# Second block of a two-block attention kernel: maxima issued ahead of query blocks, other orders at its start and its end

**Profile.** One profiled execution on the slowest core, in us unless ns is written; L12 is line 12 of the kernel. 1 busy time (PEld: TensorE's weight loads), 2 busy tenths in 40 slices (PEclk: granted clock), 3 DMA queues, 4 the chain that ended last, 5 costly groups with the idle time before them and its releaser, 6 DMA issues.

```text
span 311.4 us, 6528 instructions; the slowest of 8 cores (304.6 to 311.4 us)
## 1 busy us (share of the span) xinstructions
PE 265.1 (85%) x2056; PEld 179.7 (58%) x2056; DVE 165.6 (53%) x465; ACT 166.0 (53%) x395; POOL 136.7 (44%) x340
## 2 busy tenths in 40 slices
PE   0096688999999999999898888989798999998986
PEld 0053455566666566565454568768666676665653
DVE  4424655576667766676673353434345655565222
ACT  8024356656656677666566522554247666674410
POOL 3466332255555666635543377005424555433000
PEclk9999889999999999999999999999969999998555
DMA  5924553434443333334320100002123223221000
GB/s 100 246 80 113 137 127 65 130 101 109 108 120 91 87 78 71 73 72 94 91 56 5 38 0 2 0 12 54 40 59 68 57 47 68 66 57 47 24 11 22
DMA packets 37186, 22.01 MB, mean 71 GB/s; under 512 B 7776, under 2 KB 35936, under 8 KB 37152
## 3 DMA queue, kind: packets, MB, share of 16 engines
q1 hardware_dynamic: 37152, 21.59, 29.4%
HBM read 6.00 MB, written 0.66 MB: 21 GB/s over the span
## 4 chain that ended last, share of the span: by engine, by line
PE 55%; DVE 13%; POOL 10%; issue 8%; DMA 7%; SPq 4%; ACT 2%; POOLq 0%; DVEq 0%; ACTq 0%
PE bank L689 4%; PE bank L1040 4%; DVE negmax_a L559 3%; PE bank L716 3%; DMA X<-in_x 3%; PE bank L678 3%; PE bank L1632 3%; PE bank L653 3%; PE bank L1684 2%; PE bank L705 2%; PE bank L744 2%; PE bank L1557 2%; PE bank L1685 2%; DMA qB_l<-mT_l 2%; PE bank L1025 2%
## 5 line engine op out<-in xcount | busy, mean ns | idle before, releaser
L559 DVE TENSOR_REDUCE negmax_a<-bank 128x4 f32<-128x512 f32 (+1 forms) x80 | 53.3, 670 | 26.4 <-PE bank L689 25.6
L492 ACT ACTIVATE pT_a<-bank 128x512 f32<-128x512 f32 (+1 forms) x80 | 47.8, 599 | 25.6 <-PE bank L705 25.6
L484 ACT ACTIVATE turned_a<-bank 128x512 fp32r<-128x512 f32 (+1 forms) x48 | 24.9, 530 | 31.9 <-PE bank L678 31.9
L689 PE MATMUL bank<-kB_a,turned_a 128*128 128x512 f32 x80 | 39.7, 502 | 1.1 <-DVE negmax_a L559 1.1
L716 PE MATMUL bank<-pT_a,vpad_a 128*32 128x128 f32 (+1 forms) x640 | 33.9, 285 | 0.2 <-DVE a_a L575 0.2
L705 PE MATMUL bank<-qB_a,turned_a 128*128 128x512 f32 (+1 forms) x80 | 29.6, 402 | 0.9 <-DMA qB_a<-mT_a 0.9
L1262 POOL TENSOR_TENSOR k1B_l<-k1d_l,last_pack_sb 96x1024 fp32r<-96x1024 f32 x8 | 15.1, 1893 | 27.9 <-ACT k1d_l L1316 27.9
L716 PEld LDWEIGHTS bank<-pT_a,vpad_a 128*32 128x32 f32 (+1 forms) x640 | 12.7, 108 | 21.2 <-issue 16.6
L1431 DVE TENSOR_REDUCE negmax_l<-bank 128x4 f32<-128x464 f32 (+1 forms) x32 | 20.5, 658 | 7.9 <-PE bank L1575 6.2
L123 POOL TENSOR_TENSOR veps<-MV,eps 128x1 f32<-128x1 f32 (+2 forms) x18 | 3.4, 191 | 47.5 <-DVE MV L593 41.5
L689 PEld LDWEIGHTS bank<-kB_a,turned_a 128*128 128x128 f32 x80 | 15.2, 191 | 9.6 <-issue 4.4
(11 more groups left out here) (208 smaller groups left out, 675.9 us busy)
## 6 DMA issues: line engine op xcount, KB each, us to landing
kB_a<-turned_a SPq DMA_DIRECT2D x64, 80.0 KB, 2.2
qB_a<-turned_a SPq DMA_DIRECT2D x64, 80.0 KB, 2.2
qB_l<-qd_l SPq DMA_DIRECT2D x16, 128.0 KB, 2.5
kB_l<-kd_l SPq DMA_DIRECT2D x16, 116.0 KB, 2.4
ff_pack_sb<-in_ff_pack SPq DMA_DIRECT2D x4, 320.0 KB, 4.0
last_pack_sb<-in_last_pack SPq DMA_DIRECT2D x3, 240.0 KB, 3.3
VEC<-in_vectors SPq DMA_DIRECT2D x1, 640.0 KB, 12.3
out<-yt_l SPq DMA_DIRECT2D x8, 80.0 KB, 1.7
```

The costliest lines, as they stand in the source:

```text
L484: act.activation(blocks.turned[:, j % T_BUFS, a:b, :], bank[:, 0:128 * (b - a)].rearrange("p (g n) -> p g n", n=N), ACT.Copy).then_inc(tur ...
L492: act.activation(pT[0:keys(j), n % RING, :], T[n % 2][0:keys(j), :], ACT.Exp, scale=scale).then_inc(p_ready, 1)
L559: dve.tensor_reduce(negmax[:, j % 2, 4 * g:4 * g + 4], src, AX.X, ALU.max, negate=True).then_inc(s_reduced, 1)
L689: pe.matmul(S[n % 2][:, :], blocks.turned[:, j % T_BUFS, g, :], blocks.kB[:, j % 2, g, :, :].rearrange("p r n -> p (r n)"), start=True, st ...
```

**Timings so far.**

| | before |
|---|---|
| time, median of 2 runs | 310.83 us (309.98 to 311.68) |
| the profiled execution: its time, its span | 313.18 us, 311.4 us |
| cores of that execution: slowest, fastest | 311.4 us (clock 0.943), 304.6 us (clock 0.986) |
| Tensor, Vector, Scalar, GpSimd busy | 85%, 53%, 53%, 44% |
| chain that ended last, by engine | PE 55%, DVE 13%, POOL 10%, issue 8%, DMA 7% |
| Tensor busy in 250 to 266 us, granted clock | 15.08 of 16 us, 1.00 |
| Tensor busy in 298 to 306 us, granted clock | 7.50 of 8 us, 0.50 |

**Task.**

```python
# first block: self attention, cross attention, feed forward (last step below)
proj = h3 @ ff_w1 + ff_b1
a, g = jnp.split(proj, 2, axis=-1)
x = a * gelu(g) @ ff_w2 + ff_b2 + x
# second block, 8 heads of 20; enc = 116 context rows, ca = the other 4
hs     = mha(x @ Wq, enc @ Wk, enc @ Wv)
ca_q1  = einsum('btc,th->bch', ca, Wq_ca)[:, indices, :]   # 96 rows, repeated to 128
ca_hs1 = mha(ca_q1, x, x)
ca_hs2 = mha(ca_hs1 @ Wq, ca @ Wk_ca, ca @ Wv_ca)
out    = (hs + ca_hs2) @ Wout + b_out + x
```

**Change tried.** On the DMA queue the second pair of maxima (`maxima1`) is issued ahead of `query_blocks`. The preparation of batches 0 and 1 is placed between earlier up tiles. The four down products of stage -1 and their residuals are spread over four points, the last of them after `turn_max`. `scores2(i - 1)` and, on Vector, `less_max2(i - 1)` are moved forward. `project_out` is cut into `project_main` and `project_last`. On Tensor the last two batches follow a written-out order, `drain`. Vector's and Scalar's loops keep their stages there.

```diff
         def order(i, at):
             at(key_blocks, i + 2)
             at(maxima, i + 1)
+            at(maxima1, i + 1)
             at(query_blocks, i + 2)
-            at(maxima1, i + 1)
             at(store, i - 3)
         stages(order, -2, B + 3)
...
             act.activation(p2T[p2_rows(j), :], PRJ[p2_rows(j), 0:N], ACT.Copy).then_inc(p2T_ready, 1)
         def order(i, at):
-            at(high_halves_at, i + 2)
+            if i != -1:
+                at(high_halves_at, i + 2)
             at(copy_hsT, i - 1)
             at(exps, i, 0)
             at(exps, i, 1)
...
         def order(i, at):
             at(result, i - 3)
             at(reduce_max, i + 1, 0)
-            at(low_halves_at, i + 2)
+            if i != -1:
+                at(low_halves_at, i + 2)
+            at(reduce_max, i + 1, 1)
             if i == -1:
                 between(dve, 0)
-            at(reduce_max, i + 1, 1)
             at(divide1, i - 1)
             at(reduce_max, i + 1, 2)
             if i == -1:
                 between(dve, 1)
             at(reduce_max, i + 1, 3)
             at(copy_xT_at, i + 3)
+            at(less_max2, i - 1)
             at(copy_max, i + 1)
-            at(less_max2, i - 1)
+            if i == -1:
+                between(dve, 2)
+                between(dve, 3)
             at(divide, i)
             at(divide2, i - 1)
...
                 last = pe.transpose(TURN[:, n * g:n * g + n], src, M.ident[0:n, 0:n])
         last.then_inc(turned, 1)
-    def tensor(pe, first_stage, last_stage, between=None):
+    def tensor(pe, first_stage, between):
         def scores(j, n):
             f = 4 * j + n
             if f < 2:
...
             pe.wait_ge(mT_ready, min(j + 3, B))
             pe.matmul(PRJ[p2_rows(j), 0:N], p2[:, 2, :], E[:, :], start=True, stop=True).then_inc(p2_turned, 1)
-        def project_out(j):
-            mine = p2_rows(j)
+        def project_main(j):
             pe.wait_ge(hsT_ready, j + 1)
-            pe.wait_ge(p2T_ready, j + 1)
             pe.wait_ge(turned_copied, 3 * min(j + 5, B))
             if j + 5 > B:
                 pe.wait_ge(y_ready, j)
             for t in range(2):
                 pe.matmul(OUT, hsT[:, j % 2, N * t:N * t + N], wout[:, t, :], start=(t == 0), stop=False)
+        def project_last(j):
+            mine = p2_rows(j)
+            pe.wait_ge(p2T_ready, j + 1)
             pe.matmul(OUT, p2T[mine, :], fold.v2w[mine, j // 4, :], start=False, stop=True,
                       tile_position=(mine.start, 0)).then_inc(out_done, 1)
...
         def order(i, at):
             at(scores, i + 1, 0)
-            if i == -1:
-                between(pe, 0)
             at(scores_turned, i, 0)
             at(scores, i + 1, 1)
             at(turn_num1, i - 1)
             at(scores_turned, i, 1)
+            if i == -1:
+                at(turn_stack_at, i + 2, K_PART)
+                between(pe, 0)
             at(scores, i + 1, 2)
-            at(turn_stack_at, i + 2, K_PART)
+            if i != -1:
+                at(turn_stack_at, i + 2, K_PART)
+            at(weighted, i, 0)
+            at(turn_p2, i - 2)
             if i == -1:
                 between(pe, 1)
-            at(weighted, i, 0)
-            at(turn_p2, i - 2)
             at(scores, i + 1, 3)
+            at(turn_hs1, i - 1)
+            at(scores_turned, i, 2)
+            at(turn_x_at, i + 3)
+            at(turn_stack_at, i + 2, Q_PART)
+            at(scores2, i - 1)
             if i == -1:
                 between(pe, 2)
-            at(turn_hs1, i - 1)
-            at(scores_turned, i, 2)
-            at(turn_stack_at, i + 2, Q_PART)
-            at(turn_x_at, i + 3)
             at(weighted, i, 1)
             at(turn_max, i + 1)
             at(scores_turned, i, 3)
-            at(scores2, i - 1)
             at(turn_stack_at, i + 2, K1_PART)
+            if i == -1:
+                between(pe, 3)
             at(weighted, i, 2)
             at(turn_num, i)
             at(kv_at, i + 3)
             at(weighted, i, 3)
             at(project_at, i + 3)
-            at(project_out, i - 2)
+            at(project_main, i - 2)
+            at(project_last, i - 2)
             at(turn_hs, i)
-        stages(order, first_stage, last_stage)
+        def drain():
+            i = B - 2
+            scores(i + 1, 0)
+            scores_turned(i, 0)
+            scores(i + 1, 1)
+            turn_num1(i - 1)
+            scores_turned(i, 1)
+            scores(i + 1, 2)
+            turn_p2(i - 2)
+            weighted(i, 0)
+            scores(i + 1, 3)
+            turn_hs1(i - 1)
+            scores_turned(i, 2)
+            scores2(i - 1)
+            weighted(i, 1)
+            project_main(i - 2)
+            project_last(i - 2)
+            turn_max(i + 1)
+            scores_turned(i, 3)
+            weighted(i, 2)
+            turn_num(i)
+            weighted(i, 3)
+            turn_p2(i - 1)
+            turn_num1(i)
+            turn_hs(i)
+            i = B - 1
+            scores_turned(i, 0)
+            turn_hs1(i - 1)
+            scores_turned(i, 1)
+            project_main(i - 2)
+            project_last(i - 2)
+            weighted(i, 0)
+            scores_turned(i, 2)
+            scores2(i - 1)
+            weighted(i, 1)
+            scores_turned(i, 3)
+            weighted(i, 2)
+            turn_num(i)
+            weighted(i, 3)
+            turn_p2(i - 1)
+            project_main(i - 1)
+            turn_num1(i)
+            turn_hs(i)
+            project_last(i - 1)
+            turn_hs1(i)
+            scores2(i)
+            project_main(i)
+            turn_p2(i)
+            project_last(i)
+        stages(order, first_stage, B - 2)
+        drain()
     P = Programs()
     P.sync_start, P.sync, P.zero, P.zero_blocks, P.blank_queries, P.gpsimd = sync_start, sync, zero, zero_blocks, blank_queries, gpsimd
...
             ffn.copy_hT(act, 1, 1, 3)
             last.scalar_ca(act)
             ffn.gelu(act, 1, 0)
+            fold.scalar_fold(act)
             last.blank_queries(act, 0)
             ffn.gelu(act, 1, 1)
-            fold.scalar_fold(act)
-            last.blank_queries(act, 1)
-            ffn.gelu(act, 1, 2)
             last.high_halves(act, 0)
             fold.scalar_values_out(act)
+            ffn.gelu(act, 1, 2)
+            last.copy_turned(act, 0, last.K_PART)
+            last.blank_queries(act, 1)
             ffn.gelu(act, 1, 3)
-            for part in (last.K_PART, last.Q_PART, last.K1_PART):
-                last.copy_turned(act, 0, part)
+            last.copy_turned(act, 0, last.Q_PART)
+            last.high_halves(act, 1)
+            last.copy_turned(act, 0, last.K1_PART)
             ffn.gelu(act, 1, 4)
             M.load_table(act, ACT.Exp)
             last.scalar(act, -1, B + 2)
...
             ffn.gated(dve, 1, 1, 0)
             last.copy_xT(dve, 0)
             ffn.gated(dve, 1, 1, 1)
+            last.low_halves(dve, 0)
             ffn.gated(dve, 1, 1, 2)
-            last.low_halves(dve, 0)
+            last.copy_xT(dve, 1)
             ffn.gated(dve, 1, 1, 3)
-            last.copy_xT(dve, 1)
+            last.low_halves(dve, 1)
             ffn.gated(dve, 1, 1, 4)
             def between(dve, point):
-                ffn.residual(dve, 4 + 2 * point)
-                ffn.residual(dve, 5 + 2 * point)
+                ffn.residual(dve, 4 + point)
             last.vector(dve, -1, B + 3, between)
...
             ffn.turn_h(pe, 7)
             ffn.down(pe, 3)
             ffn.up_tile(pe, 1, 0)
-            ffn.up_tile(pe, 1, 1)
             fold.tensor_fold(pe)
             last.turn_x(pe, 0)
-            ffn.up_tile(pe, 1, 2)
+            ffn.up_tile(pe, 1, 1)
             last.kv(pe, 0)
             last.project(pe, 0)
             fold.tensor_values_out(pe)
-            ffn.up_tile(pe, 1, 3)
+            ffn.up_tile(pe, 1, 2)
             last.turn_stack(pe, 0, last.K_PART)
             last.turn_x(pe, 1)
+            ffn.up_tile(pe, 1, 3)
             last.turn_stack(pe, 0, last.Q_PART)
+            last.kv(pe, 1)
+            last.project(pe, 1)
             last.turn_stack(pe, 0, last.K1_PART)
             ffn.up_tile(pe, 1, 4)
-            last.kv(pe, 1)
-            last.project(pe, 1)
             def between(pe, point):
-                if point == 0:
-                    ffn.down(pe, 4)
-                ffn.down(pe, 5 + point)
-            last.tensor(pe, -1, B + 2, between)
+                ffn.down(pe, 4 + point)
+            last.tensor(pe, -1, between)
 def kernel(**inputs):
```

**Forecast.** Tensor was taken to bound the second block, pausing only at head and tail; 1.9 + 0.5 + 1.5 + 0.3 = 4.2 us off 310.83 us gave 306.6 us, range 302.8 to 310.5 us.

**Effect.** The edit saved 3.0% of the run time.

The changed kernel took 303.37 us (median of 11 runs, 300.66 to 306.26), the kernel before beside it 311.84 us (median of 10). The ratio is 0.9699, with a 95% interval of 0.9658 to 0.974. That is faster by 3.0%, about 9.4 us of 311.84. The ratio compares fast executions alone, as in some executions the cores of one die run slower at a lower clock, so it is not the quotient of the two medians.

A forecast was written before the change was run, and what follows sets the result against it.

The forecast's parts named there:

- The head: Start of the second block: closing Tensor's gaps, preparing batches 0 and 1 earlier, keeping the clock; 1.9 + 0.5 + 1.5 us.
- two gaps: Tensor's waits before turn_max (0.92 us) and the first scores_turned (0.99 us) mostly close behind moved down products: 1.9 us.
- the earlier preparation: Batches 0 and 1 prepared between earlier up tiles take some 0.5 us more of Tensor's 2.26 us idle in 218 to 226 us.
- the clock: After 218 to 226 us: clock had fallen to 0.64 for 8 us; shorter gaps keep it up, half counted, 1.5 us.
- The tail: Last batches: cutting the output product hides little, as project_main of the last batch waits for Vector's addition; gain 0.3 us.
- a way to lose 0.7 us each time: Both last batches: turn_p2 waits about 0.7 us for divide2; with gelu 3 us later, about 313 us; slower by over 2%: 0.03.
- The clock at the end: Tail: the clock stays full for longer; not in the sum, only in the range's low end of 302.8 us, for head or tail.

The follow-up runs named there:

- the whole middle order of the change: Kernel before with, from stage 0 on, turn_x ahead of the query turns, scores2 ahead of the second weighted product, less_max2 ahead of copy_max; ratio 0.9733.
- the new head alone: Kernel before with earlier preparation of batches 0 and 1 and down products and residuals at four points; middle, end and DMA order unchanged; ratio 0.9873.

**Why the prediction was right or wrong.**

**Main cause.** The 3.0% come mostly from one move in the middle of the pipeline: `scores2(i - 1)` is issued ahead of the second weighted product (with Vector's `less_max2` moved forward to match). With only that moved, the kernel took 0.972 of the time before; with the whole middle order of the change 0.9733; the whole change took 0.9699. With everything of the change but the middle order it took 0.9875. Before, Tensor stood 0.47 us in a middle batch for `less_max2` and, in four of six batches, 0.25 us for the copy of `xT`, and a batch took 9.55 us. With `scores2` moved neither wait is left, and a batch of the changed kernel takes 8.70 us. Over the five intervals from the second batch to the seventh that is 3.9 us on every core (45.3 to 41.4 us with the middle order alone). The other part of its 8.3 us is Tensor's clock at the end: it had been at 0.50 after the last batch's first turned scores on six of eight cores, and with the new middle order its mean there was 0.79 to 0.82 on all eight; with the whole change it was 0.64 to 0.86.

**What went wrong in the prediction.** It said that Tensor runs without a pause between the gaps of head and tail, so that a gain can come only from there, and so gave the middle no term at all. The window of 250 to 266 us said otherwise: Tensor was busy 15.08 of 16 us, and the idle 0.92 us in under two batches stands at the same two places each time, places at which the diff moves instructions. A share of 94% was taken for a full engine. The term that is missing from the sum is the middle: 3.9 us of waits when its order was tried alone, and with it a faster clock at the end. The Trainium skill, Perfetto Trace Analysis, section Identifying the Most-Contended Engine, says that matmul busy time tells little of how near Tensor is to its limit, and has the reader look at the share of the peak rate that the matmuls reach and at the share of weight loads instead. The trace agrees as far as the weight loads go: in that window they filled 11.40 of 16 us before and 12.08 us after, so 94% busy still left room.

**The other terms.**

- The head, forecast at 1.9 us for two gaps, 0.5 us for the earlier preparation and 1.5 us for the clock, 3.9 us in all. The new head alone gave a ratio of 0.9873, about 4.0 us. The waits of 0.92 and 0.99 us ahead of `turn_max` and the first turned scores became 0 and 0.19 us. In the 8 us ahead of those scores Tensor had stood 2.2 us on every core, and on seven of eight the clock then fell; with the new head it stood 0.2 us and none fell. What the clock cost there shows between two cores of the kernel before: from the first batch's turned scores to the second's the slowest took 10.88 us at 0.70, and the one that kept 1.00 took 9.52 us, so about 1.4 us. That the sum came out right is in part luck: on the average of eight cores the second batch began 5.9 us earlier, and some of it was given back behind that point.
- The tail, counted as 0.3 us of gain. Alone, the written-out end made the kernel 0.7% slower, about 2.2 us, so the sign was wrong. One mechanism was the one forecast: the large product of the last batch waits for Vector's addition of the batch before, which comes after `divide2`; in the changed kernel it stood 1.77 us. The other was named only as a way to lose 0.7 us each time: `turn_p2` behind the last weighted products, which stood 0.90 us each time. The Trainium skill, PSUM — Partial Sum Buffer, section Engine vs sequencer instructions, says that Vector's queue is strictly first in, first out and that matmuls start in program order. By that rule Tensor had to stand ahead of `project_main` until Vector came to the addition, and the trace agrees (addition from 292.96 us on, product at 293.43 us).
- The clock at the end, left as a hope of the low end of the range. With the middle order alone the same four products took 0.81 instead of 1.44 us, and from the last batch's first turned scores to the last addition it took 13.86 instead of 18.40 us. Two cores of the kernel before differ as much in that stretch, 13.22 us at a mean clock of 0.90 and 18.40 us at 0.50, so this part is the clock and not shorter waits. The whole change gave much of it back: 17.06 us on its slowest core, 15.3 us on most others, with the waits of its written-out end.
- The DMA order had no term. Between two kernels that differ in nothing else up to their end it was worth about 0.9 us, once.

**The parts together.** 0.9733 x 0.9873 x 1.0072 = 0.968, against 0.9699 for the whole. That near match hides that the parts do not simply multiply: in the changed kernel the middle order was worth 0.9699 / 0.9875 = 0.982, less than alone, and the written-out end cost 2.2% (0.9482 without it) and not 0.7%. The end is the one part of the change that hurt it. Open are why the clock falls on some cores and not on others that run the same program with the same waits, and why the stretch from the second to the seventh batch took 1.1 us longer on average with the new head alone.

**What to carry to other kernels.**

In a steady loop read one whole period of the bounding engine, row by row, and multiply each wait by its count: 0.25 and 0.47 us looked small beside gaps of 1 us at the head, and came to 3.9 us against 1.9 us. An engine that is 94% busy can have waits in it; look whether the diff moves something near them. One group of instructions can close two waits: `scores2`, issued earlier, gave its own consumer time, and standing between `turn_x` and `turn_max` it gave Vector time for the copy of `xT`.

An order written by hand for the last batches has to be written for every engine: here Tensor's moved and Vector's did not, and the cut product waited for Vector. Check it against the plain loop order, which was 2.2% faster.

Where the slowest core sets the time, read the same stretch on all cores. A core that kept the clock shows what the same program takes without its loss, so waits and clock can be told apart without another run.

**What was not expected of the hardware.**

The middle order was worth more than its waits. Put in alone, it took 3.9 us out of the stretch from the second batch to the seventh, which runs at full clock, and the kernel became 8.3 us faster. Most of the difference is the granted clock, which fell later: from 282 to 290 us it was 1.00 on the slowest core and had been 0.77. That shorter waits keep the clock up longer is borne out by eight cores against eight in one execution each; how the one leads to the other these runs do not show.

Cores of one execution with the same program differ in that clock. Before, the core with mean clock 0.986 took 304.6 us and the one with 0.943 took 311.4 us, with the same 45.3 us from the second batch to the seventh. So part of what an order change brings is how many cores keep the clock to the end.
